# A two-layer graph network and an expert layer: layer 1's rows split as they are made, layer 2's turn of rows moved, a third row buffer for the experts

### What does this kernel compute?

```
N, D = 1250, 512            # nodes, features; 41250 edges, sorted by dst
def conv_max(x, src, dst, W_rel, b, W_root):
    agg = segment_max(x[src], dst, N)
    agg = where(isfinite(agg), agg, 0)
    return agg @ W_rel.T + b + x @ W_root.T
h = relu(conv_max(layernorm(x), ..., layer 1))
h = relu(conv_max(h, ..., layer 2))
x = x + h
xn = layernorm(x)
probs = softmax(xn @ Wr, axis=0)           # 8 experts
vals, idx = top_k(probs.T, 512)
hid = gelu(xn[idx] @ W1 + b1)              # (8, 512, 256)
y = vals * (hid @ W2 + b2)                 # (8, 512, 512)
out = x + zeros.at[idx].add(y)
```

### What was edited?

In layer 1 the row of a finished tile is clamped (`clamp`), split into three bf16 parts (`hidden_rows`, `split_a`, `split_b`, `rest_parts`) and scattered to a new DRAM table `hotd` beside `tab2`; layer 2 loads `hot` from it. The gathers of `x` are issued before layer 1. Both layers share one order of TensorE's work, in which the turn of rows and the logits stand behind pair 9. The experts' rows have three buffers, and a fetch stands at the top of the loop.

```diff
@@ -49,2 +49,3 @@
 HPARTS = ((0, 2), (2, 5), (5, NC))
+HSTARTS = {lo: i for i, (lo, hi) in enumerate(HPARTS)}
 
@@ -91,2 +92,3 @@
         xnd = dram("xnd", (NS, D))
+        hotd = dram("hotd", (TROWS, 3 * D), BF16)
         ttd = dram("ttd", (NQ, TC * P), BF16)
@@ -104,3 +106,2 @@
         accg = weights[:, 12 * C * D - 2 * D:].rearrange("p (a d) -> p a d", a=2)
-        hx = weights[:, 8 * C * D:8 * C * D + NC * D].rearrange("p (c d) -> p c d", c=NC)
 
@@ -158,2 +159,5 @@
         own_row = [big_xs[:, q, 1, :] for q in range(NQ)]
+        split_row = [weights[:, 8 * C * D + q * 3 * D // 2:8 * C * D + (q + 1) * 3 * D // 2].bitcast(BF16)
+                     for q in range(NQ - 1)] + [LT[:, 0:3 * D // 2].bitcast(BF16)]
+        parts_of = lambda q: split_row[q].rearrange("p (w d) -> p w d", w=3)
         oned = [m.bitcast(BF16).rearrange("p (q m) -> p q m", q=NQ)
@@ -173,3 +177,4 @@
                   .rearrange("p (q v b) -> p q v b", q=NQ, v=7) for i in range(2)]
-        rows_e = [mem[:, i * 4 * D:(i + 1) * 4 * D].rearrange("p (b d) -> p b d", b=4) for i in range(2)]
+        rows_e = [[mem[:, (4 * i + b) * D:(4 * i + b + 1) * D] for b in range(4)] for i in range(2)] + \
+            [[x2t[:, :]] + [m[:, :, :].rearrange("p c m -> p (c m)") for m in (rootT, aggT, xnT)]]
         hidden = [mem[:, (8 + 2 * i) * D:(10 + 2 * i) * D].rearrange("p (f m) -> p f m", f=FC) for i in range(2)]
...
@@ -253,3 +258,3 @@
         s_w1 = [sem(f"s_w1_{e}") for e in range(NX)]
-        s_rowsin = [sem(f"s_rowsin{i}") for i in range(2)]
+        s_rowsin = [sem(f"s_rowsin{i}") for i in range(3)]
         v, a, t, g, s = nc.vector, nc.scalar, nc.tensor, nc.gpsimd, nc.sync
@@ -731,2 +736,4 @@
                                  bass.IndirectOffsetOnAxis(nodei[:, q:q + 1], 0)).then_inc(S["xs"], 16)
+        for q in range(NQ):
+            g.indirect_dma_start(xs[q], None, x, bass.IndirectOffsetOnAxis(nodei[:, q:q + 1], 0)).then_inc(S["xin"], 16)
         v.wait_ge(S["tab"], n_tab)
@@ -745,3 +752,3 @@
         tables = (tab1, tab2[0:N + 1, :])
-        tab2c = tab2[0:N, :].rearrange("(c p) d -> p c d", p=CN)
+        hotc = hotd[0:N, :].rearrange("(c p) k -> p c k", p=CN)
         for l in range(2):
@@ -771,8 +778,3 @@
 
-            if l:
-
-                for i, (c0, c1) in enumerate(HPARTS):
-                    for lo, hi in PARTS:
-                        s.dma_start(hx[lo:hi, c0:c1, :], tab2c[lo:hi, c0:c1, :]).then_inc(s_hx[i], 16)
-            else:
+            if l == 0:
                 after(s, cv, n_meta)
@@ -791,2 +793,9 @@
             after(s, ca, n_idx1)
+            if l:
+                s.wait_ge(S["sch"], 16 * NQ)
+                s.wait_ge(S["pairs"], NQ * PAIRS)
+                for i, (c0, c1) in enumerate(HPARTS):
+                    for lo, hi in PARTS:
+                        s.dma_start(hot[lo:hi, c0:c1, :, :].rearrange("p c w d -> p c (w d)"), hotc[lo:hi, c0:c1, :])\
+                            .then_inc(s_hx[i], 16)
 
@@ -843,5 +852,2 @@
                 for q in range(NQ):
-                    g.indirect_dma_start(xs[q], None, x, bass.IndirectOffsetOnAxis(nodei[:, q:q + 1], 0))\
-                        .then_inc(S["xin"], 16)
-                for q in range(NQ):
                     g.wait_ge(S["h"], q + 1)
@@ -849,2 +855,5 @@
                         .then_inc(S["sc"], 16)
+                    g.wait_ge(S["hl"], q + 1)
+                    g.indirect_dma_start(hotd, bass.IndirectOffsetOnAxis(nodeo[:, q:q + 1], 0), split_row[q], None)\
+                        .then_inc(S["sch"], 16)
 
@@ -901,2 +910,9 @@
 
+            def clamp(q):
+
+                v.wait_ge(S["h"], q + 1)
+                if q:
+                    v.wait_ge(S["hl"], q)
+                v.tensor_scalar(hst[:, :], own_row[q], TOP, None, ALU.min).then_inc(S["hc"], 1)
+
             def add_and_moments(q):
@@ -938,15 +954,15 @@
                 pe_pair(k, 2)
-                pe_pair(k, 3)
                 pool_pair(lo + 2)
+                if q:
+                    add_and_moments(q - 1) if l else clamp(q - 1)
+                pe_pair(k, 3)
                 pe_pair(k, 4)
-                if l and q:
-                    add_and_moments(q - 1)
+                pe_pair(k, 5)
                 with v.Fori(3, m) as i:
                     pool_pair(lo + i)
-                pe_pair(k, 5)
                 if l and q:
                     normalize(q - 1)
-                pool_pair(lo + m)
                 pe_pair(k, 6)
                 pe_pair(k, 7)
+                pool_pair(lo + m)
                 pe_pair(k, 8)
@@ -982,9 +998,2 @@
                 v.wait_ge(S["fin"], NQ)
-                v.wait_ge(S["pairs"], NQ * PAIRS)
-                n_high2 = {}
-                for i, (c0, c1) in enumerate(HPARTS):
-                    v.wait_ge(s_hx[i], 32)
-                    for c in range(c0, c1):
-                        cv.link(v.tensor_scalar(hx[0:CN, c, :], hx[0:CN, c, :], TOP, None, ALU.min))
-                        n_high2[c] = cv.do(v.tensor_copy(hot[0:CN, c, 0, :], hx[0:CN, c, :]))
                 v.wait_ge(S["gn"], NQ)
@@ -1002,3 +1011,5 @@
                 vec_tile(l * NQ + q)
-            if l:
+            if l == 0:
+                clamp(NQ - 1)
+            else:
 
@@ -1081,2 +1092,4 @@
                         t.wait_ge(S["pa"], k * PAIRS + (j - 1))
+                    if k == NQ and j in HSTARTS:
+                        t.wait_ge(s_hx[HSTARTS[j]], 32)
                     for i in range(KP):
@@ -1087,8 +1100,16 @@
 
-            def own(k):
-                pairs(k, (8,))
-                root(k)
-                root_product(k, (0, 1))
-                pairs(k, (9,))
-                root_product(k, (2, 3))
+            def split_a(q):
+
+                t.wait_ge(S["hh"], q + 1)
+                if q:
+                    t.wait_ge(S["hl"], q)
+                t.matmul(pl[:, :], ident[:, :], hst[:, :], start=True, stop=False)
+                t.matmul(pl[:, :], nident[:, :], parts_of(q)[:, 0, :], start=False, stop=True).then_inc(S["sa"], 1)
+
+            def split_b(q):
+
+                t.wait_ge(S["hm"], q + 1)
+                t.matmul(pl[:, :], ident[:, :], hst[:, :], start=True, stop=False)
+                t.matmul(pl[:, :], nident[:, :], parts_of(q)[:, 0, :], start=False, stop=False)
+                t.matmul(pl[:, :], nident[:, :], parts_of(q)[:, 1, :], start=False, stop=True).then_inc(S["sb"], 1)
 
@@ -1097,50 +1118,23 @@
                 pairs(k, (0, 1))
-                neighbours(k - 1)
+                if q:
+                    neighbours(k - 1)
+                    neighbours_product(k - 1, (0, 1))
                 pairs(k, (2,))
-                neighbours_product(k - 1, (0, 1))
-                pairs(k, (3,))
-                neighbours_product(k - 1, (2, 3))
-                pairs(k, (4, 5, 6))
-                if l:
+                if q:
+                    neighbours_product(k - 1, (2, 3))
+                pairs(k, (3, 4))
+                root(k)
+                pairs(k, (5,))
+                root_product(k, range(C))
+                if l == 0 and q:
+                    split_a(q - 1)
+                pairs(k, (6, 7))
+                if l == 0 and q:
+                    split_b(q - 1)
+                pairs(k, (8, 9))
+                if l and q:
                     turn_rows(q - 1)
-                pairs(k, (7,))
-                if l:
                     logits(q - 1)
-                own(k)
-
-            if l == 0:
-                pairs(0, range(8))
-            else:
-                n_low2, n_mid2, banks2 = {}, {}, (pt0, pt1, pl)
 
...
-                t.wait_ge(S["h"], NQ)
-                middle2(0)
-                middle2(1)
-                for c in range(NC):
-                    low2(c)
-                    if c + 2 < NC:
-                        middle2(c + 2)
-                    if 1 <= c < 9:
-                        after(t, ca, n_low2[c - 1])
-                        pairs(NQ, (c - 1,))
-                after(t, ca, n_low2[NC - 1])
-            own(l * NQ)
-            for q in range(1, NQ):
+            for q in range(NQ):
                 pe_tile(l * NQ + q)
@@ -1148,2 +1142,5 @@
             neighbours_product(l * NQ + NQ - 1)
+            if l == 0:
+                split_a(NQ - 1)
+                split_b(NQ - 1)
 
@@ -1166,17 +1163,18 @@
 
-            def act_tile_1(k):
-                aggregate(k)
-                one_hot(k + 2, k % 2)
-                a.wait_ge(S["gn"], k + 1)
-                a.activation(own_row[k], pg, ACT.Relu).then_inc(S["h"], 1)
-
-            def act_tile_2(k):
-                q = k - NQ
-                aggregate(k)
-                if q + 2 < NQ:
-                    one_hot(k + 2, k % 2)
-                if q < NX - 1:
-                    a.dma_start(w2s[:, q, :, :], fw2[q, :, :].rearrange("(c p) d -> p c d", p=P)).then_inc(S["fw"], 16)
-                if q == NQ - 1:
```

(104 more changed lines are left out.)

### What did one profiled run look like?

The page is one execution under the profiler, slowest core; times in us unless marked ns, Lnnn a source line. Parts: engine busy times, 40 slices in busy tenths (PEclk is TensorE's granted clock), DMA queues, the critical chain, the costliest instruction groups (busy, mean ns, idle before and its releaser), DMA issues.

```text
span 1157.5 us, 9788 instructions
## 1 busy us (share of the span) xinstructions
PE 749.7 (65%) x2593; PEld 347.6 (30%) x2593; DVE 728.3 (63%) x1323; ACT 230.7 (20%) x271; POOL 559.8 (48%) x551
## 2 busy tenths in 40 slices
PE   0246278777776665586856776585483515888787
PEld 0133033333332232232423233242141213343342
DVE  4869578877877874367676767867776694112120
ACT  0283422222202222121211120120100100111112
POOL 6450565566666667363244344345457002445334
PEclk9778599999988897798887978887896757889899
DMA  5630665556655666664445355456455602456446
GB/s 132 185 103 13 193 197 160 171 162 177 179 176 166 185 195 214 167 177 130 143 142 154 120 172 147 133 184 184 116 152 169 200 0 73 73 85 115 92 73 72
DMA packets 65660, 164.32 MB, mean 142 GB/s; under 512 B 16473, under 2 KB 20869, under 8 KB 65600
## 3 DMA queue, kind: packets, MB, share of 16 engines
q0 software_dynamic: 41440, 126.86, 41.2%
q1 hardware_dynamic: 16887, 17.17, 5.4%
q10 hardware_dynamic: 7288, 19.76, 4.9%
HBM read 144.44 MB, written 19.18 MB: 141 GB/s over the span
## 4 chain that ended last, share of the span: by engine, by line
PE 39%; DVE 33%; issue 9%; POOL 8%; DMA 6%; ACT 3%; DVEq 2%; ACTq 0%; POOLq 0%; SPq 0%
PE pp L1084 16%; PE prow L1057 6%; DVE weights L897 6%; DVE acc L886 5%; PE pp L1402 4%; PE prow L1026 4%; PE prow L1045 3%; DMA mem<-xnd,slot_of 2%; POOL out L1441 2%; DVE weights L899 2%; DVE acc L959 2%; DVE acc L888 2%; POOL mem L1430 2%; DVE mem L1259 1%; DMA mem<-tab,ic 1%
## 5 line engine op out<-in xcount | busy, mean ns | idle before, releaser
L829 POOL DMA_INDIRECT mem<-tab,ic x372 | 388.7, 1045 | 344.4 <-DVE weights L897 109.2
L1084 PE MATMUL pp<-weights,slots 128*128 128x512 bf16 x1200 | 324.1, 418 | 127.1 <-DVE acc L886 60.9
L886 DVE TENSOR_TENSOR acc<-acc,pp 128x1024 f32<-128x1024 f32 x180 | 219.3, 1218 | 139.8 <-PE pp L1084 136.8
L1084 PEld LDWEIGHTS pp<-weights,slots 128*128 128x128 bf16 x1200 | 121.7, 105 | 325.4 <-issue 83.5
L897 DVE TENSOR_TENSOR weights<-weights,mem 128x1024 f32<-128x1024 f32 x166 | 203.2, 1224 | 21.7 <-DVE weights L897 12.1
L1441 POOL DMA_INDIRECT out<-mem,node_of x32 | 51.8, 1618 | 101.0 <-ACT mem L1419 81.1
L1057 PE MATMUL prow<-weights,aggT 128*128 128x512 f32 x160 | 84.1, 654 | 1.4 <-ACT aggT L1165 1.4
L1026 PE MATMUL prow<-ident,xin 128*128 128x128 f32 x40 | 11.1, 434 | 102.7 <-DVE xin L924 102.7
L1045 PE MATMUL prow<-weights,rootT 128*128 128x512 f32 x160 | 77.3, 605 | 0.0
L1370 DVE COPY weights<-prow 128x512 f32<-128x512 f32 x32 | 21.7, 690 | 72.7 <-PE prow L1026 72.6
L1402 PE MATMUL pp<-weights,mem 128*128 128x512 f32 x128 | 66.8, 646 | 0.0
(11 more groups left out here) (350 smaller groups left out, 805.0 us busy)
## 6 DMA issues: line engine op xcount, KB each, us to landing
slots<-ttd ACTq DMA_DIRECT2D x20, 640.0 KB, 5.3
mem<-tab,ic POOLq DMA_INDIRECT x372, 3.7
weights<-in_L_ffn_W SPq DMA_DIRECT2D x9, 512.0 KB, 8.1
weights<-in_L_ffn_W ACTq DMA_DIRECT2D x7, 512.0 KB, 4.1
xnd<-xin ACTq DMA_DIRECT2D x10, 256.0 KB, 3.5
mem<-in_x SPq DMA_DIRECT2D x2, 1120.0 KB
tab<-mem SPq DMA_DIRECT2D x1, 2240.0 KB
weights<-in_L_gnn_W_rel SPq DMA_DIRECT2D x2, 1024.0 KB, 12.9
```

Source lines behind the costliest of these rows:

```text
L829: g.indirect_dma_start(ring[:, h * PAIR + k, :], None, tables[l], bass.IndirectOffsetOnAxis(ic[:, j * PAIR + k:j * PAIR + k + 1], 0))\
L886: v.tensor_tensor(acc[:, :, :], acc[:, :, :], pp[j % 2][:, :, :], ALU.max).then_inc(S["pa"], 1)
L1084: ins = t.matmul(pp[j % 2][:, i, :], sel[u][:, j * KP + i, :], hot[:, j, w, :], start=w == 0, stop=w == 2)
```

### How long did it take before?

| what | value |
| --- | --- |
| median of 3 runs | 1156.08 us |
| span of the profiled execution | 1157.5 us |
| TensorE busy (matmul) | 749.7 us, 65% |
| VectorE busy | 728.3 us, 63% |
| ScalarE busy | 230.7 us, 20% |
| GpSimd busy | 559.8 us, 48% |
| layer 1, 320 to 530 us with the turn of the layers | TensorE 141.3, VectorE 138.4, GpSimd 128.9 of 210 us |
| layer 2, 580 to 860 us | TensorE 184.0, VectorE 204.9, GpSimd 127.9 of 280 us |
| experts, 1000 to 1157 us | TensorE 130.1, VectorE 26.7, GpSimd 64.2 of 157 us |

### What was expected?

The prediction took layer 2 to be bounded by the hand-over between TensorE and VectorE, neither engine being full. Its terms summed as 1156 - 45 - 12 + 5 - 20 = 1084 us, with 1058 to 1118 us for 8 in 10.

### Faster or slower?

Faster: a run takes 11.4% less time than it did.

The change makes the kernel faster: 1027.14 us (median of 10 runs, 1025.25 to 1029.85) against 1157.79 us (median of 10 runs, 1154.53 to 1166.71) for the kernel before in the same comparison; ratio 0.8863, 95% interval 0.8843 to 0.8883. One run of a kernel further down, that with two row buffers, fell into a slower state of the chip (1358.73 us, the others at most 1029.02), and its median leaves that run out. The forecast was 1084 us with 1058 to 1118 us: the right side, but 57 us too little gained, and outside the range.

The account below looks back on a forecast made before the run.

Parts of the forecast that it names:

- layer 2's turn of rows: Layer 2: TensorE idles 102.7 us, about 10 us a tile, waiting for VectorE's normalized row; pair 7 onward queues behind.
- 45 us forecast: Layer 2, merge to merge: a tile falls from 40.4 to 35 us, taken as 5 us on 9 tiles.
- The tile after: Layer 2: falls towards VectorE's busy time of 30 us, but taken as 35 us because the gathers must keep pace.
- the great item: Layer 2: TensorE's 102.7 us idle before the normalized rows' turn, which the change puts behind pair 9.
- 5 us lost forecast: Layer 1: five added matmuls, a clamp and three copies cost 0.5 us a tile, 5 us in all.
- 12 us forecast: Between the layers: loading split parts, starting on the first two chunks, and dropping first-tile splits saves 12 us.
- GpSimd's tail: Turn of the layers: keeps its length, as ten gathers leave it and ten scatters come.
- the last item: Turn of the layers: the splits between the pairs of layer 2's first tile go; part of the 12 us.
- the first chunks: Turn of the layers: the load has half again as many bytes, but its first two chunks are enough to start.
- Its 7.5 us between the load's end and the first pair: Turn of the layers: layer 2's first pair was said to start at 492.7 us, 7.5 us behind the reload's end.
- 20 us forecast: Expert loop: 6 waits of 3.5 to 3.7 us for fetched rows, with the half-speed matmuls behind them, save 20 us.
- the third buffer: Expert loop: lets the fetch be issued an expert earlier, removing 6 waits; 20 us with the half-speed matmuls.

### Why the kernel became faster, and why the prediction gained too little

The main cause is TensorE's order of work within a tile. VectorE's 180 maxima over the pairs took 219 us before and after, but its wait for the pairs went from 136.8 to 26.2 us. With the order put back and the rest of the change kept (one of VectorE's ring maxima also stayed where the change had put it), the kernel took 1132.27 us against 1027.14, VectorE's wait was 141.4 us, and layer 2 took 375.4 us (before the change 374.8, after it 299.0).

The direction was forecast rightly, the size was not: 1084 us forecast, 1027.14 measured. By the traces' stages the kernel gained 134.3 us where the prediction's terms add up to 72. Of the 62 us between, 33.5 lie in layer 1, 30.8 in layer 2 and 9.7 in the experts; the turn of the layers gave 8.3 us less than forecast and the start lost 3.4. The step that failed is that the prediction saw one wait, TensorE's ahead of layer 2's turn of rows, as what the new order removes. It put no price on the own rows' turn and product between pairs 8 and 9, which delayed VectorE in both layers and proved the greater part.

1. **Layer 2: 45 us forecast, 75.8 us measured; the term was mis-sized three times.** The tile before was read from one pair of merges, 40.4 us; over nine tiles it was 374.8 / 9 = 41.6 us, since the last three took 42.5 to 47.5 us. That is 11 us. The tile after was put at 35 us, out of respect for the gathers; it came to 299.0 / 9 = 33.2 us, which is 16 us. And 40.4 - 35 was rounded down to 5, which is 4 us. VectorE is now busy 269 of the 298 us from 496 to 794 us. The gathers had room to keep pace: over both layers GpSimd's waits for VectorE's maxima over the ring to free a slot fell from 109.2 + 60.0 us to 66.2 + 25.0 us.

2. **The turn of rows was taken for the great item; it was the smaller one.** The prediction argued from TensorE's 102.7 us of idleness ahead of that turn. Most of it was not the turn's: pair 7, the next work in the queue, also had to wait until VectorE had taken the maximum over pair 5, which stood behind its inner loop. In the nine tiles between the merges of layer 2 TensorE stood 98.1 us ahead of the turn, but only 2.6 us in each, 23.5 us together, lay behind that maximum. With the turn alone put back ahead of pair 7 the kernel became 25 us slower. With the own rows alone put back between pairs 8 and 9, which the prediction named but gave no size, it became 55 us slower: 19.2 us in layer 1, 45.8 in layer 2, less 6.1 at the turn of the layers. A wait of TensorE counts only as far as VectorE then waits for a pair: VectorE's wait for pairs rose by 26.8 us in the first of these runs, by 54.3 in the second and by 115.2 with the whole order put back, and the times by 25, 55 and 105. The two together are 80 us of the 105. The other 25 us were not taken apart: the neighbours' product, moved ahead by a pair, VectorE's own order around pairs 3 and 4, and what the parts do together. VectorE's wait ahead of pair 3, which stands next to that product, was about 9 us in layer 1 and 20 in layer 2 before, and is gone after. The move of pair 5 ahead of the inner loop gives none of it as far as a run shows: with it alone undone the kernel took 1021.46 us.

3. **Layer 1: 5 us lost forecast, 28.5 us won.** This is the term with the wrong sign. The prediction looked at what is new in layer 1, the split, and did not ask what the shared order does there, though the own rows stood between the same pairs in both layers. With the whole order put back layer 1 took 303.5 us, so the order is worth 40.8 us there. That kernel's layer 1 was 12.3 us longer than the 291.2 us before the change, with the split as the likely reason; in the new order, leaving out the clamp and the five matmuls a tile (not the copies and scatters) made it only 1.5 us shorter. That the split would cost little was right, that it would be all was wrong. The gathers of `x`, moved ahead of layer 1, can have cost no more than the few us by which the first merge came later (165.3 against 161.9 us).

4. **The clock gave more.** In layer 2 the mean granted clock of TensorE rose from 0.82 to 0.92 of 2.4 GHz, in layer 1 from 0.91 to 0.97. With the whole order put back it was 0.82 and 0.94. Before, six matmuls of a pair took 2.77 us right behind the 8.26 us of idleness, which is the 1.2 GHz level, and 1.46 us a little later. The Trainium skill, "TensorE: Matmul & The Clock Gate", section "What's actually happening", says that the gate is set by how busy the engine has been lately; this case's rows agree. A wait taken away thus also shortened the work behind it: about the same matmuls in layer 2 kept TensorE busy for 244.3 us before and 223.3 us after. What that alone was worth in the kernel's time was not measured.

5. **Turn of the layers: 12 us forecast, 3.7 us measured.** From layer 1's last merge to the start of the load it took 453.14 - 427.97 = 25.2 us (before 473.45 - 453.15 = 20.3). GpSimd's tail kept its length, as forecast: from its first issue to its last 25.5 us before, 26.1 us after. But it began 10.35 us ahead of the last merge before, and 6.35 us after. The load takes 25.2 us against 11.8; half again as many bytes would make it 17.7 us, and what made it longer still is open. TensorE began layer 2's pairs at 456.56 us, when the first part had landed, but stood again until the last part had, at 478.50 us. Against that, no split lies between the pairs: from the end of the load to the first merge it is 494.66 - 478.37 = 16.3 us, before 523.59 - 485.27 = 38.3. The prediction priced the last item and took the first chunks to be enough; that was the step that failed here. Its 7.5 us between the load's end and the first pair were misread as well: the row at 492.74 us is VectorE's first maximum over the ring, and TensorE had begun its first pair at 485.53 us, as the load ended.

6. **Experts: 20 us forecast, 29.7 us measured.** An expert took 23.6 us before (five of them from 1003.43 to 1121.63 us), 18.55 us after. The 3.5 to 3.7 us that the prediction named are the transfer's; TensorE's idleness for the fetched rows was 4.90 us at expert 2 and 3.05 to 3.41 us at experts 3 to 7, 21.0 us in all. That alone is the 20 us of the forecast, so the half-speed matmuls behind the waits, which it named too, had no price. By the rows they make up the rest: with the mean granted clock at 0.91 from 1000 to 1150 us before and 1.00 from 890 to 1010 us after, TensorE's busy time an expert fell from 20.3 to 18.2 us. And the reason given was wrong: not the third buffer but the place of the fetch (and of the lists that it needs) ahead of the output's adds in GpSimd's queue does it. With two buffers and the early fetch the kernel took 1027.18 us, ratio 0.8864 against 0.8863.

The Trainium skill, "PSUM — Partial Sum Buffer", section "Engine vs sequencer instructions", says that matmuls start and complete in program order. The trace agrees: pair 7's bank was free at 626.48 us, and its matmuls began only at 629.99 us, behind the turn of 629.08. GpSimd's fetches, which stood behind its adds, show the same on another queue.

### What carries over to other kernels?

Where two engines hand work to one another over two buffers, look at what stands in the producer's queue between two hand-overs, and put it where the consumer is busy with something else; here that was worth 105 of 131 us. Size such a move by the consumer's wait for the hand-over (136.8 us here, of which 110.6 were won), not by the producer's idleness: of that, only the part counts in which the work behind could have started. And ask it of every stage that shares the order. Before a buffer is added, ask whether the transfer only stands too late in a queue.

### What did the runs show that I had not expected?

- Of TensorE's 98.1 us of idleness ahead of layer 2's turn of rows only 23.5 us were the turn's; for the rest the next pair's bank was not free either.
- The clamp and the five matmuls a tile cost layer 1 only 1.5 us in the new order, while in the old order the whole split, with copies and scatters, left layer 1 12.3 us longer than before. How much of that is the order is not shown.
- Taking maximum 5 ahead of VectorE's loop brought nothing: 1021.46 us without that move, 1027.14 with it.
- The gain came with a second one: in layer 2 the waits went, and with them the mean granted clock rose from 0.82 to 0.92.
